# Layer 1's attention probabilities divided by GpSimd, a shorter routing sequence, and a new order of steps

## The chip, the cores and the metric

The kernel runs as one program on 8 cores of one Trainium2 chip. The batch of 16 sequences of 256 tokens is split over the cores, two sequences for each; the cores exchange nothing. The metric is the device time of the slowest core in microseconds. A core has five engines that run side by side, each with an instruction queue of its own that is worked off strictly in order: TensorE (PE; its weight loads are PEld), VectorE (DVE), ScalarE (ACT), GpSimd (POOL) and SyncE (SP), which only issues DMAs here. An engine waits for another on semaphores.

## The reference

Two post-norm transformer layers on x of 16 x 256 x 128:

```
x = layernorm(x + attn0(x));  x = layernorm(x + ffn0(x))
x = layernorm(x + attn1(x));  x = layernorm(x + ffn1(x))

attn1: scores = q k^T / 8 + bias[bucket(k - q)]      16 heads of 64, 256 keys
       out    = softmax(scores) v @ o_w^T
ffn1:  scores = sigmoid(x gate_w^T)                  16 experts
       inds   = top_k(scores + expert_bias, 8)
       comb   = scores[inds] / sum(scores[inds]) * 2.826      0 where not picked
       y      = sum_e comb_e * down_e(silu(gate_e x) * up_e x)  +  the shared expert
```

attn0 is attention in windows of 64 tokens with 16 memory keys, behind an RMS norm. ffn0 is a gated FFN whose inputs and weights are rounded in blocks of 16 to an FP4 grid.

## The kernel before, in words

All activations stay on the core. A token tile is 128 tokens, a sequence is two of them. Layer 1's attention runs over 16 groups of two heads: 2 sequences x 2 halves x 4 pairs. Each pair goes through these steps, all written in one function that emits every engine's instructions:

- `qk1`, `v1`: projections on PE, as three fp32r products of high and low parts (lines 550 to 552).
- `S1`: scores on PE (L735). DVE adds the bias, writes `e` and takes the row maximum (L1078).
- `E1`: ACT takes the exponential in place and sums each row (L948).
- `D1`: DVE inverts the sums (L1086) and multiplies the four 128x256 pieces of `e` by them (L1090), two pieces for each head.
- `T1`: PE transposes `e` (L751), ACT copies the result to `pT` (L915).
- `V1`: PE multiplies by `v1` (L769), ACT copies to `oT` (L959). `P1` is the output projection (L678).

`e` and `pT` have two buffers each, so that two pairs are under way. In the same stretch of time run the second sequence's ffn0 (steps `qx`, `xq`, `gate`, `upper`, `qh`, `hT`, `down`) and the preparation of the expert weights (`we`: ACT makes the high part, L883, POOL the low part, L1266). The raw weights of layer 1 are treated so before (`w1`, L872 and L1261).

The expert stage takes each of 17 experts for each sequence: gate and up products (`up`, L550 to L552), SiLU on ACT (L977), product on DVE (L1196), the routing weight spread over 128 partitions by a matmul with `pick` (`cb`, L824), another product on DVE (L1210), split into high and low part (`hi`: ACT L986, POOL L1298), and down products (`dn`, L835 to L837). The routing weights come from `gates` (PE), an exponential (ACT) and 18 small DVE operations in six steps (`route`, L1156 to L1181). Each of them waits until the one ahead of it is complete. `combT` then transposes the three bf16 parts of the result (L790).

What sets the order: each engine walks one list, `plan`, and emits its own part of each step. The list is the steps sorted by the numbers in `TIMETABLE`; one kind of step has one row, in which the n-th number is the place of its n-th step. A step's place therefore orders it on all engines at once. SP issues its DMAs in the order in which they are written. `line` (L563, then ACT L892) is a matmul that makes the position bias from `onehot` and `emb`; both arrive by DMA (L491, L492). `mem` is a set of four copies on POOL.

Of the kernel before, what the change touches and what calls it, by code (L numbers as in the profile page):

```python
# [7 lines left out]
F32R = mybir.dt.float32r  # L8
# [8 lines left out]
P = 128  # L17
# [12 lines left out]
MASKED = -1e30  # L30

# [23 lines left out]
TOP = 8  # L55
ROUTE_SCALE = 2.826
PARTS = 3
# [49 lines left out]
def all_steps():  # L107
# [6 lines left out]
    def each(many, count=None):  # L114
# [19 lines left out]
        "combT": each(seqs), "cb": [x for x in experts if x[1] < EXPERTS and x[1] % 2 == 0], "up": experts, "mix": experts,  # L134
# [8 lines left out]
    "rms": (0, 16),  # L143
    "scale": (1, 25),
    "mem": (4, 47),
# [15 lines left out]
    "gate": (95, 96, 150, 152),  # L161
    "upper": (99, 100, 157, 158),
    "qh": (104, 105, 106, 109, 110, 111, 116, 117, 160, 162, 164, 165, 168, 169, 173, 174),
    "hT": (124, 125, 183, 184),
    "down": (126, 187),
    "norm_ffn0": (127, 189),
    "line": (26,),
# [13 lines left out]
    "gates": (253, 319),  # L181
    "route": (251, 257, 268, 275, 279, 280, 320, 328, 340, 342, 357, 358),
    "combT": (285, 371),
# [3 lines left out]
    "mix": (296, 297, 305, 307, 309, 317, 318, 326, 334, 335, 345, 346, 353, 361, 368, 372, 373, 382, 392, 393, 394,  # L187
# [8 lines left out]
}  # L196

# [1170 lines left out]
```

## Time and profile before

| | us |
|---|---|
| median of 2 runs | 235.45 (230.8 and 240.11) |
| the profiled execution, its own time | 227.89 |
| its span on core 3, the slowest | 226.1 (all cores 221.1 to 226.1) |
| PE busy in the span | 201.5 (89%) |
| DVE busy | 162.4 (72%) |
| ACT busy | 147.2 (65%) |
| POOL busy | 78.8 (35%) |

The span is the time from the first to the last instruction of a core; the execution's own time is 1.8 us longer. A busy share is an average over stages with different limits. On the time axis of the span, the first layer takes up to about 84 us, layer 1's attention with the second sequence's ffn0 lies from 84 to 173 us, and the experts run from there to 222.4 us. Busy time of PE is the union of the matmuls' durations; a matmul of 256 columns is shown for 0.28 us, while the next one starts 0.12 us after it. A short wait can so be hidden in what looks busy.

### The profile page before, as it was taken

How to read it: one execution, taken by the hardware profiler on the slowest of the kernel's cores; microseconds unless marked ns; L12 is line 12 of the kernel's file. 1: busy time of each engine (PE TensorE's matmuls, PEld its weight loads, DVE VectorE, ACT ScalarE, POOL GpSimd, SP SyncE). 2: the span in 40 equal slices, each digit the busy share in tenths (PEclk: the TensorE clock that was granted, in tenths of full speed). 3: DMA queues.
4: the chain of work that ended last, by engine and by line, in shares of the span. 5: the costliest groups of instructions: out<-in, count | busy, mean ns of one | idle time of the engine just before them, and what ended most of it. 6: DMA issues, size and time to landing. Idle time of an engine off the chain costs nothing.

```text
span 226.1 us, 5298 instructions; the slowest of 8 cores (221.1 to 226.1 us)
## 1 busy us (share of the span) xinstructions
PE 201.5 (89%) x1835; PEld 164.5 (73%) x1835; DVE 162.4 (72%) x557; ACT 147.2 (65%) x401; POOL 78.8 (35%) x102
## 2 busy tenths in 40 slices
PE   7797998998988969899999999989779998999980
PEld 6677688977756857566767578766548997999970
DVE  0434898669778469899979778888861786876844
ACT  2445847446796415897669998597878394575640
POOL 1154300750440922001331632203102763574871
PEclk9997999999999999999999999999997999999998
DMA  5897198998100017000000536000000000000001
GB/s 113 162 176 167 22 114 222 199 201 160 27 3 0 3 12 291 1 3 0 0 4 0 124 124 188 12 0 3 3 0 0 0 3 1 3 0 1 3 1 46
DMA packets 9594, 13.53 MB, mean 60 GB/s; under 512 B 2480, under 2 KB 7056, under 8 KB 9568
## 3 DMA queue, kind: packets, MB, share of 16 engines
q1 hardware_dynamic: 9280, 12.67, 26.1%
q10 hardware_dynamic: 288, 0.52, 1.1%
q8 instruction: 15, 0.25, 0.4%
q14 instruction: 11, 0.09, 0.1%
HBM read 12.41 MB, written 0.79 MB: 58 GB/s over the span
## 4 chain that ended last, share of the span: by engine, by line
PE 50%; ACT 19%; DVE 14%; issue 7%; DMA 4%; SPq 3%; POOL 2%; DVEq 0%; POOLq 0%; ACTq 0%
ACT e L948 8%; PE shared L678 7%; DMA raw<-in_w_qkv 4%; PE outs L656 4%; PE shared L550 3%; DVE e L1090 3%; DVE e L1078 3%; PE shared L552 3%; PE shared L551 3%; ACT pT L915 3%; PE turned L639 3%; PE scores L550 2%; PE scores L552 2%; PE scores L551 2%; PE scores L735 2%
## 5 line engine op out<-in xcount | busy, mean ns | idle before, releaser
L948 ACT ACTIVATE e<-e,neg_max 128x256 f32<-128x256 f32 x64 | 31.8, 502 | 4.2 <-DVE neg_max L1078 4.2
L915 ACT ACTIVATE pT<-turned 128x512 f32<-128x512 f32 (+1 forms) x48 | 26.1, 593 | 7.1 <-PE turned L751 5.4
L1298 POOL TENSOR_TENSOR h_lo<-pT,h_hi 128x256 fp32r<-128x256 f32 x34 | 24.5, 737 | 14.5 <-ACT h_hi L986 14.0
L1078 DVE CUSTOM_DVE_ANT_0 e<-scores,bias 128x256 f32<-128x256 f32 x64 | 23.2, 419 | 3.8 <-PE scores L735 3.1
L550 PE MATMUL shared<-xT_hi,w_hi 128*128 128x256 f32 x64 | 20.5, 321 | 3.9 <-DVE xT_lo L1031 1.2
L1090 DVE TENSOR_SCALAR e<-e,inv_sum 128x256 f32<-128x256 f32 x64 | 20.5, 362 | 1.1
L751 PE MATMUL turned<-ident,e 128*128 128x128 f32 x128 | 17.8, 278 | 2.4 <-DVE e L1090 1.7
L986 ACT ACTIVATE h_hi<-pT 128x256 fp32r<-128x256 f32 x34 | 13.6, 417 | 8.9 <-DVE pT L1210 6.5
L1266 POOL TENSOR_TENSOR w_lo<-raw,w_hi 128x384 fp32r<-128x384 f32 x8 | 7.9, 1006 | 31.9 <-ACT w_hi L883 31.9
L552 PE MATMUL shared<-xT_hi,w_lo 128*128 128x256 f32 x64 | 18.8, 293 | 0.0
L551 PE MATMUL shared<-xT_lo,w_hi 128*128 128x256 f32 x64 | 18.7, 292 | 0.0
L751 PEld LDWEIGHTS turned<-ident,e 128*128 128x128 f32 x128 | 14.1, 141 | 6.2 <-DVE e L1090 4.1
L735 PE MATMUL scores<-kT,qT 64*128 64x256 f32 x128 | 18.1, 401 | 0.3 <-DVE neg_max L1078 0.2
L550 PEld LDWEIGHTS shared<-xT_hi,w_hi 128*128 128x128 f32 x64 | 12.9, 202 | 7.1 <-issue 1.5
L678 PE MATMUL shared<-w_out,oT 128*128 128x128 f32 x128 | 15.7, 277 | 1.2 <-ACT oT L918 0.8
L769 PE MATMUL outs<-pT,v 128*64 128x256 f32 x128 | 16.3, 392 | 0.3 <-ACT pT L915 0.3
L678 PEld LDWEIGHTS shared<-w_out,oT 128*128 128x128 f32 x128 | 14.8, 192 | 2.2 <-DVE resid L1094 1.0
L895 ACT ACTIVATE qT<-shared 128x256 f32<-128x256 f32 x20 | 7.7, 383 | 12.6 <-PE shared L552 12.4
L735 PEld LDWEIGHTS scores<-kT,qT 64*128 64x128 f32 x128 | 11.2, 186 | 3.8 <-issue 2.6
L1210 DVE TENSOR_TENSOR pT<-e,outs 128x256 f32<-128x256 f32 x32 | 12.4, 417 | 1.5 <-PE outs L824 0.4
L1196 DVE TENSOR_TENSOR e<-e,scores 128x256 f32<-128x256 f32 x21 | 8.5, 419 | 7.0 <-ACT e L977 6.8
L1266 POOL TENSOR_TENSOR experts_lo<-raw,experts_hi 128x384 fp32r<-128x384 f32 x9 | 8.8, 1003 | 13.1 <-ACT experts_hi L883 13.1
(199 smaller groups left out, 566.5 us busy)
## 6 DMA issues: line engine op xcount, KB each, us to landing
bias<-line_scratch SPq DMA_DIRECT2D x8, 384.0 KB, 12.6
raw<-in_w_qkv SPq DMA_DIRECT2D x10, 256.0 KB, 8.9
raw<-in_experts SPq DMA_DIRECT2D x3, 576.0 KB, 5.6
raw<-in_experts SPq DMA_DIRECT2D x2, 768.0 KB, 5.7
w_out<-in_w_out SPq DMA_DIRECT2D x2, 512.0 KB, 5.5
raw<-in_w_qkv ACTq DMA_DIRECT2D x2, 256.0 KB, 5.5
line_scratch<-ffn_hT SPq DMA_DIRECT2D x1, 511.0 KB, 9.0
pick<-in_pick SPq DMA_DIRECT2D x1, 320.0 KB, 5.8
```

The source lines that it names most:

```text
L550: pe.matmul(out, a_hi[:, a_cols], b_hi[:, b_cols], start=True, stop=False)
L551: pe.matmul(out, a_hi[:, a_cols], b_lo[:, b_cols], start=False, stop=False)
L552: return pe.matmul(out, a_lo[:, a_cols], b_hi[:, b_cols], start=False, stop=True)
L678: mm = pe.matmul(bank[:, 0:P], oT[:, t % QT, c, :], tile_of(w_out, c), start=(c == 0), stop=(c == 2 * PAIRS - 1))
L735: mm = pe.matmul(scores[:, par, qt * SEQ:(qt + 1) * SEQ], qT[r, half, pair, q0:q0 + P], kT[r, half, pair, k0:k0 + SEQ], start=True, stop=True)
L751: mm = pe.transpose(tile_of(turned, c), e[:, b, q:q + P], ident[:, :])
L915: act.activation(pT[0:rows, b, part], turned[0:rows, part], ACT.Copy).then_inc(ready.sem, 1)
L948: ins = act.activation(part, part, ACT.Exp, bias=neg_max[:, b, c:c + 1], scale=-1.0, accum_out=prob_sum[:, b, c:c + 1])
L1078: dve.tensor_tensor_reduce(e[:, b, c * SEQ:(c + 1) * SEQ], scores[:, par, qt * SEQ:(qt + 1) * SEQ], bias[:, half * HALF + 2 * pair + par, ...
L1090: ins = dve.tensor_scalar(part, part, inv_sum[:, b, c:c + 1], None, ALU.mult)
L1266: pool.tensor_tensor(lo, raw[:, src], hi.bitcast(F32), ALU.subtract).then_inc(w1_ready.sem, 1)
L1298: pool.tensor_tensor(h_lo[:, g % RING, :], h[:, g % 3 * SEQ:(g % 3 + 1) * SEQ], h_hi[:, g % RING, :].bitcast(F32), ALU.subtract).then_inc( ...
```

## The change

1. In `D1` DVE keeps the reciprocal. The 64 multiplications of `e` by it move to POOL.
2. `route` has 13 operations for each sequence. Maximum and replacement of the two tiles are issued in pairs, so that one does not wait for the one just ahead of it; the comparison with the picked entries and the multiplication are one operation, as are the two scalings at the end.
3. The result is split into two fp32r parts instead of three bf16 parts. `combT` transposes fp32 and `cb` multiplies in fp32r.
4. `pick` is read as 80x16 and widened by a broadcast in the matmul. Its DMA of 320 KB, issued behind the weights' DMAs, becomes one of 5 KB issued ahead of them, plus a small cast on POOL.
5. The numbers in `TIMETABLE` are all new.

```diff
-    "mem": (4, 47),
+    "mem": (1, 6),
-    "S0": (15, 24, 31, 36, 67, 76, 94, 98),
+    "S0": (17, 24, 34, 46, 61, 72, 89, 94),
-    "line": (26,),
-    "w1": (64, 91, 92, 93, 119, 120),
+    "line": (20,),
+    "w1": (63, 64, 117, 118, 120, 150),
...
@@ D1 on DVE
                         dve.reciprocal(inv_sum[:, b, two], prob_sum[:, b, two]).then_inc(inverse1.sem, 1)
-                        dve.wait_ge(*inverse1.after(step, par + 1))
-                        for c in (2 * par, 2 * par + 1):
-                            part = e[:, b, c * SEQ:(c + 1) * SEQ]
-                            ins = dve.tensor_scalar(part, part, inv_sum[:, b, c:c + 1], None, ALU.mult)
-                        ins.then_inc(probs1.sem, 1)
@@ D1 on POOL
+                elif kind == "D1":
+                    b = shifted1.number[("S1", *at)] % 2
+                    for par in range(2):
+                        pool.wait_ge(*inverse1.after(step, par + 1))
+                        for c in (2 * par, 2 * par + 1):
+                            part = e[:, b, c * SEQ:(c + 1) * SEQ]
+                            ins = pool.tensor_scalar(part, part, inv_sum[:, b, c:c + 1], None, ALU.mult)
+                        ins.then_inc(probs1.sem, 1)
+                elif kind == "pick":
+                    pool.wait_ge(route_loaded, 48)
+                    pool.tensor_copy(pick[:, :], pick_in[:, :]).then_inc(pick_ready, 1)
@@ route on DVE
                         for t in range(QT):
-                            part, top = slice(t * EXPERTS, (t + 1) * EXPERTS), slice(t * TOP, (t + 1) * TOP)
-                            chained(dve.max(best[:, s, top], select[:, s, part]))
-                            chained(dve.match_replace(left[:, s, part], best[:, s, top], select[:, s, part], MASKED))
+                            stepped(dve.max(best[:, s, top[t]], select[:, s, part[t]]))
+                        for t in range(QT):
+                            settled(QT - 1)
+                            stepped(dve.match_replace(left[:, s, part[t]], best[:, s, top[t]], select[:, s, part[t]], TAKEN))
+                        settled()
                     elif n == 2:
-                        chained(dve.tensor_tensor(taken[:, s, :], left[:, s, :], select[:, s, :], ALU.not_equal))
-                        chained(dve.tensor_tensor(picked[:, s, :], score[:, s, :], taken[:, s, :], ALU.mult))
+                        chained(dve.scalar_tensor_tensor(picked[:, s, :], left[:, s, :], TAKEN, score[:, s, :], ALU.is_equal,
+                                                         ALU.mult))
...
                     elif n == 4:
-                        for m, (whole, after) in enumerate(((scaled, rest), (rest, rest2), (rest2, None))):
-                            part = parts[:, s * QT:(s + 1) * QT, m * EXPERTS:(m + 1) * EXPERTS]
-                            chained(dve.tensor_copy(part, by_tile(whole)))
-                            if after is not None:
-                                chained(dve.tensor_tensor(by_tile(after), by_tile(whole), part, ALU.subtract))
+                        hi, lo = (parts[:, s * QT:(s + 1) * QT, m * EXPERTS:(m + 1) * EXPERTS] for m in range(PARTS))
+                        chained(dve.tensor_copy(hi.bitcast(F32R), by_tile(scaled)))
+                        chained(dve.tensor_tensor(lo.bitcast(F32R), by_tile(scaled), hi, ALU.subtract))
@@ cb on PE
-                        mm = pe.matmul(comb_of(s, n + m), pick[:, (n + m) * P:(n + m + 1) * P], combT[:, cols], start=True,
+                        mm = pe.matmul(comb_of(s, n + m), pick[:, n + m:n + m + 1].broadcast_to([ROUTED, P]), combT[:, cols], start=True,
                                        stop=True)
```

Three places show what the new order does. First PE near the start of the program, behind the first scores of layer 0 (`mask`, then `kT,qT`). Before:

```order
L618 MATMUL scores<-mask,ident 128x320 x2
L626 MATMUL scores<-kT,qT 64x80 x16
L550 MATMUL shared<-xT_hi,w_hi 128x256
L551 MATMUL shared<-xT_lo,w_hi 128x256
L552 MATMUL shared<-xT_hi,w_lo 128x256
```

The same place of the changed kernel, whose line numbers are 3 lower here:

```order
L615 MATMUL scores<-mask,ident 128x320 x2
L623 MATMUL scores<-kT,qT 64x80 x16
L560 MATMUL shared<-ffn_wT,emb 16x511
L547 MATMUL shared<-xT_hi,w_hi 128x256
L548 MATMUL shared<-xT_lo,w_hi 128x256
```

The matmul of `line`, which reads `onehot` (in `ffn_wT`) and `emb`, now stands ahead of the projections of the second half's heads. Before it stood behind four of them and the next scores.

Second POOL in the middle of layer 1's attention, where the expert weights' low parts are made. Before:

```order
L1271 TENSOR_TENSOR rstd<-var_eps,minus_half 128x2
L1266 TENSOR_TENSOR experts_lo<-raw,experts_hi 128x384 x9
L1266 TENSOR_TENSOR w_lo<-raw,w_hi 128x384
L1271 TENSOR_TENSOR rstd<-var_eps,minus_half 128x1 x2
L1266 TENSOR_TENSOR w_lo<-raw,w_hi 128x384 x7
```

And of the changed kernel:

```order
L1280 TENSOR_TENSOR rstd<-var_eps,minus_half 128x2
L1267 TENSOR_SCALAR e<-e,inv_sum 128x256 x12
L1275 TENSOR_TENSOR experts_lo<-raw,experts_hi 128x384 x4
L1267 TENSOR_SCALAR e<-e,inv_sum 128x256 x4
L1275 TENSOR_TENSOR experts_lo<-raw,experts_hi 128x384
L1267 TENSOR_SCALAR e<-e,inv_sum 128x256 x4
L1275 TENSOR_TENSOR experts_lo<-raw,experts_hi 128x384
```

The multiplications stand between the low parts, in one queue with them.

Third DVE at the end of layer 1's attention. Before, the routing operations were spread over four places between the last pairs; this is one of them:

```order
L1086 RECIPROCAL inv_sum<-prob_sum 128x2
L1090 TENSOR_SCALAR e<-e,inv_sum 128x256 x2
L1171 RECIPROCAL inv_total<-total 128x2
L1172 TENSOR_TENSOR picked<-picked,inv_total 128x32
L1174 TENSOR_SCALAR scaled<-picked 128x32
L1078 ISA e,neg_max<-scores,bias 128x256
```

In the changed kernel the whole sequence stands behind the last pair's reciprocals:

```order
L1087 RECIPROCAL inv_sum<-prob_sum 128x2 x2
L1152 TENSOR_SCALAR one_plus<-e_neg 128x32
L1153 RECIPROCAL score<-one_plus 128x32
L1154 TENSOR_TENSOR select<-score,expert_bias 128x32
L1161 MAX best<-select 128x8 x2
L1164 MATCH_REPLACE left<-best,select 128x16 x2
L1167 SCALAR_TENSOR_TENSOR picked<-left,score 128x32
L1169 TENSOR_REDUCE total<-picked 128x2
L1171 RECIPROCAL inv_total<-total 128x2
L1172 SCALAR_TENSOR_TENSOR scaled<-picked,inv_total 128x32
L1178 CAST parts<-scaled 128x2x16
L1179 TENSOR_TENSOR parts<-scaled,parts 128x2x16
```

No score operation of a pair has a routing operation ahead of it any more.

## Rows read from the trace of the kernel before

**Rows 1.** Core 3's span and clock.
```profile
core 3: 226.1 us, clock 0.981
```

**Rows 2.** Busy us of PE, PEld, DVE, ACT, POOL by stretch; then PEclk, DMA.
```profile
84.00:110.00 26.00, 24.12 (x158) 17.27 (x159) 24.26 (x92) 20.19 (x62) 5.00 (x5) 1.00 0.19 67
110.00:136.00 26.00, 24.49 (x184) 18.11 (x184) 20.93 (x93) 21.90 (x72) 8.73 (x10) 1.00 0.19 55
136.00:150.00 14.00, 12.86 (x108) 10.44 (x106) 12.23 (x53) 10.71 (x35) 2.78 (x4) 1.00 0.27 81
150.00:173.00 23.00, 20.22 (x140) 14.45 (x138) 15.76 (x75) 19.02 (x57) 4.00 (x4) 0.93 0.00 1
```

**Rows 3.** Chain of waits in order of time: start us, us, what.
```profile
127.37 3.95 ACT e L948 x16
...
160.55 0.62 DVE e L1090 x2
...
168.44 0.63 DVE e L1090 x2
```

**Rows 4.** DVE groups: line, op, shapes, count | busy us, mean ns | idle before.
```profile
L1090 DVE TENSOR_SCALAR e<-e,inv_sum 128x256 f32<-128x256 f32 x64 | 20.5, 362 | 1.1
...
L1086 DVE RECIPROCAL inv_sum<-prob_sum 128x2 f32<-128x2 f32 x32 | 5.1, 160 | 1.5 <-ACT e L948 1.3
```

**Rows 5.** PE's waits from 84 to 182 us: total, times, longest.
```profile
PE turned L751 <- DVE e L1090: 1.7, 2, 1.1
```

**Rows 6.** POOL groups, the same columns as rows 4.
```profile
L1298 POOL TENSOR_TENSOR h_lo<-pT,h_hi 128x256 fp32r<-128x256 f32 x34 | 24.5, 737 | 14.5 <-ACT h_hi L986 14.0
...
L1266 POOL TENSOR_TENSOR w_lo<-raw,w_hi 128x384 fp32r<-128x384 f32 x8 | 7.9, 1006 | 31.9 <-ACT w_hi L883 31.9
...
L1251 POOL COPY kT<-mem_k 128x128 f32<-128x128 f32 x8 | 2.0, 294 | 4.5 <-DMA mem_k<-in_mem_k 4.5
...
L1235 POOL MEMSET ffn_wq<- 32x128 f32 x2 | 0.3, 199 | 0.1
```

**Rows 7.** Timeline of POOL and of DVE near 136 us: start, us, instruction.
```profile
133.84 2.92 POOL L1266 TENSOR_TENSOR experts_lo<-raw,experts_hi 128x384 fp32r<-128x384 f32 x3 [5.57 <-ACT experts_hi L883]
...
135.81 1.10 DVE L1090 TENSOR_SCALAR e<-e,inv_sum 128x256 f32<-128x256 f32 x1
```

**Rows 8.** Stretches around two idle times of PE, columns of rows 2.
```profile
17.00:19.00 2.00, 0.69 (x4) 0.48 (x4) 1.93 (x7) 1.50 (x3) 1.74 (x2) 1.00 1.20 220
19.00:21.00 2.00, 2.00 (x11) 2.00 (x12) 0.29 (x4) 0.69 (x3) 0.69 (x1) 0.58 0.68 218
...
167.00:169.00 2.00, 0.89 (x6) 0.57 (x6) 1.60 (x7) 1.22 (x5) 0.00 (x0) 1.00 0.00 0
...
171.00:173.00 2.00, 2.00 (x11) 1.59 (x12) 0.33 (x1) 1.90 (x3) 1.00 (x1) 0.52 0.00 0
```

**Rows 9.** The instructions on `ffn_wT`: its DMA's issue, and the time to landing.
```profile
L492 SPq DMA_DIRECT2D ffn_wT<-in_onehot x1: 421/421/421, 12.1 to 12.1; - x1
...
DMA to landing us min/median/max: 7.9/7.9/7.9
```

**Rows 10.** PE's timeline near the start.
```profile
16.11 0.78 PE L626 MATMUL scores<-kT,qT 64*64 64x80 f32 x32
18.07 0.39 PE L550 MATMUL shared<-xT_hi,w_hi 128*128 128x256 f32 x1 [1.17 <-ACT v L901]
...
23.05 0.45 PE L618 MATMUL scores<-mask,ident 128*128 128x320 bf16 x2
...
24.14 1.02 PE L563 MATMUL shared<-ffn_wT,emb 32*16 32x511 f32 x2
```

**Rows 11.** Chain of waits near 60 us, columns of rows 3.
```profile
60.28 1.56 ACT w_hi L872 x3
```

**Rows 12.** DVE's timeline: the second sequence's routing, first and last operation.
```profile
184.66 0.18 DVE L1156 TENSOR_SCALAR one_plus<-e_neg 128x32 f32<-128x32 f32 x1 [0.38 <-ACT e_neg L963]
...
196.32 0.18 DVE L1179 CAST parts<-rest 128x32 bf16<-128x32 f32 x1
```

**Rows 13.** Matmuls of `cb`: ns min/median/max, first and last start us.
```profile
L824 PE MATMUL outs<-combT,pick x32: 270/273/285, 176.2 to 215.4; 80*128 80x256 bf16 x32
```

More of the change, by code:

```diff
@@ L30 @@
 MASKED = -1e30
+TAKEN = -3e38
 WIN = 64
@@ L56 @@
 ROUTE_SCALE = 2.826
-PARTS = 3
+PARTS = 2
 SPLIT = PARTS * EXPERTS
@@ L133, in all_steps @@
         "we": each(range(ALL)), "turn2": each(seqs), "gates": each(seqs), "route": each(seqs, ROUTE_STEPS),
-        "combT": each(seqs), "cb": [x for x in experts if x[1] < EXPERTS and x[1] % 2 == 0], "up": experts, "mix": experts,
+        "combT": each(seqs), "pick": [()], "cb": [x for x in experts if x[1] < EXPERTS and x[1] % 2 == 0], "up": experts, "mix": experts,
         "hi": experts, "dn": experts, "yT": each(seqs), "y": each(seqs), "norm_ffn1": each(seqs),
@@ L142 @@
 TIMETABLE = {
-    "rms": (0, 16),
-    "scale": (1, 25),
-    "mem": (4, 47),
+    "rms": (0, 15),
+    "scale": (2, 18),
+    "mem": (1, 6),
     "turn0": (5, 33),
[14 rows of a table removed]
[L161 to L166, printed above, removed]
-    "line": (26,),
[13 rows of a table removed]
-    "gates": (253, 319),
-    "route": (251, 257, 268, 275, 279, 280, 320, 328, 340, 342, 357, 358),
-    "combT": (285, 371),
[3 rows of a table removed]
-    "mix": (296, 297, 305, 307, 309, 317, 318, 326, 334, 335, 345, 346, 353, 361, 368, 372, 373, 382, 392, 393, 394,
[8 rows of a table removed]
[14 rows of a table added]
+    "gate": (93, 95, 152, 153),
+    "upper": (96, 97, 158, 159),
+    "qh": (98, 102, 103, 104, 106, 107, 108, 114, 160, 161, 162, 170, 171, 172, 175, 177),
+    "hT": (122, 123, 185, 186),
+    "down": (124, 189),
+    "norm_ffn0": (125, 193),
+    "line": (20,),
[13 rows of a table added]
+    "gates": (278, 329),
+    "route": (275, 280, 281, 282, 283, 284, 338, 339, 346, 359, 367, 368),
+    "combT": (294, 381),
+    "pick": (276,),
[3 rows of a table added]
+    "mix": (297, 298, 299, 305, 317, 318, 323, 331, 332, 334, 350, 351, 356, 358, 360, 365, 366, 379, 382, 383, 386,
[8 rows of a table added]
 }
@@ L281, in network @@
         gate_w, expert_bias = sb("gate_w", [P, EXPERTS]), sb("expert_bias", [P, EXPERTS])
-        combT = sb("combT", [ROUTED, TOKENS], BF16)
+        combT = sb("combT", [ROUTED, TOKENS], F32R)
         RC = QT * EXPERTS
-        e_neg, one_plus, score, select, left, taken, picked, scaled, rest, rest2 = (
-            sb(n, [P, SEQS, RC]) for n in ("e_neg", "one_plus", "score", "select", "left", "taken", "picked", "scaled",
-                                           "rest", "rest2"))
+        e_neg, one_plus, score, select, left, picked, scaled = (
+            sb(n, [P, SEQS, RC]) for n in ("e_neg", "one_plus", "score", "select", "left", "picked", "scaled"))
         best = sb("best", [P, SEQS, QT * TOP])
         total, inv_total = sb("total", [P, SEQS, QT]), sb("inv_total", [P, SEQS, QT])
-        parts = sb("parts", [P, TILES, ROUTED], BF16)
+        parts = sb("parts", [P, TILES, ROUTED])
+        pick_in, pick = sb("pick_in", [ROUTED, EXPERTS]), sb("pick", [ROUTED, EXPERTS], F32R)
         silu, prod = e[:, 0, 0:3 * SEQ], e[:, 1, 0:3 * SEQ]
@@ L316, in network @@
         w2_hi, w2_lo = (sb(x, [P, E_FIRST * E_COLS], F32R) for x in ("experts_hi", "experts_lo"))
-        pick = sb("pick", [ROUTED, EXPERTS * P], BF16)
         h_hi, h_lo = sb("h_hi", [P, RING, SEQ], F32R), sb("h_lo", [P, RING, SEQ], F32R)
@@ L513, in _ @@
             for to, src in ((gate_w[:, :], d["gate_w"]),
-                            (expert_bias[:, :], d["expert_bias"].unsqueeze(0).broadcast_to([P, EXPERTS]))):
+                            (expert_bias[:, :], d["expert_bias"].unsqueeze(0).broadcast_to([P, EXPERTS])),
+                            (pick_in[:, :], d["pick"])):
                 sp.dma_start(to, src).then_inc(route_loaded, 16)
@@ L526, in _ @@
                 sp.dma_start(raw[:, chunk_cols(k)], d["experts"][:, first * E_COLS:end * E_COLS]).then_inc(we_loaded[k], 16)
-            sp.wait_ge(*normed.after(("norm_ffn0", SEQS - 1)))
-            sp.dma_start(pick[:, :], d["pick"]).then_inc(route_loaded, 16)
             for s in range(SEQS):
@@ L965, in _ @@
                     s = at[0]
-                    act.activation(combT[:, s * SEQ:(s + 1) * SEQ], bank.bitcast(BF16)[0:ROUTED, 0:SEQ], ACT.Copy)\
+                    act.activation(combT[:, s * SEQ:(s + 1) * SEQ], bank[0:ROUTED, 0:SEQ], ACT.Copy)\
                        .then_inc(read.sem, 1)
@@ L999, in chained, with settled @@
                 ins.then_inc(route_steps, 1)
-                dve.wait_ge(route_steps, route_count)
+            def settled(back=0):
+                dve.wait_ge(route_steps, route_count - back)
                 dve.sem_inc(passed, 1)
+            def chained(ins):
+                stepped(ins)
+                settled()
             for step in plan:
@@ L1333 @@
     row = np.arange(ROUTED)[:, None]
-    picked = (row < SPLIT) & (row % EXPERTS == np.arange(EXPERTS * P)[None, :] // P)
+    picked = (row < SPLIT) & (row % EXPERTS == np.arange(EXPERTS)[None, :])
     experts = np.stack([with_shared(L1_ffn_w_gate, L1_ffn_shared_gate_w), with_shared(L1_ffn_w_up, L1_ffn_shared_up_w),
@@ L1351 @@
         "w_out_1": rows_to_columns(lay(L1_attn_o_w, 1, 0)),
-        "pick": picked.astype(ml_dtypes.bfloat16),
+        "pick": picked.astype(np.float32),
         "gate_w": lay(L1_ffn_gate_w, 1, 0),
```

21 lines of the change are left out of this document (11 added, 10 removed), and 72 rows, old and new, of the table TIMETABLE.

## The prediction, written before the changed kernel was run

> **What bounds the kernel now.** I read the cores' spans first: core 3 is the slowest, at 226.1 us [rows 1]. Then the busy times by stretch. PE is busy over 85% of every stretch of layer 1's attention, but no engine fills it: from 84 to 110 us DVE is as full as PE (24.3 and 24.1 of 26 us), from 110 to 136 us ACT has 21.9, and from 150 to 173 us none is full [rows 2]. Queues are in order, so the question is who is late where. The chain of waits answers: between 103 and 136 us it is made of ACT's exponentials, of which the piece at 127.37 is one, and between 142 and 169 us nearly all of DVE, with the multiplications by the inverse sums as its largest single part [rows 3]. PE waits for these twice, 1.7 us in total [rows 5].
>
> What can be won there at most: PE's idle time is 1.9 + 1.5 + 1.1 + 2.8 = 7.3 us over the four stretches [rows 2]. To it comes a loss that is counted as busy. At 167 to 169 us PE does 0.89 us of work in 2, and right after that the granted clock is 0.52, that is 1.2 GHz instead of 2.4 [rows 8]. It lasts from about 169.5 to 173 us, and half of these 3.5 us, some 1.7 us, is loss. Together 9.0 us is the ceiling.
>
> **The change, part by part.**
>
> *Multiplications off DVE.* 64 instructions, 20.5 us busy [rows 4]; two in a row take 0.62 us [rows 3], so the queue gives back 32 x 0.62 = 20 us. The 32 reciprocals (5.1 us) [rows 4] stay. DVE's load over 84 to 173 us, the sum of the four stretches, falls from 73.2 us [rows 2] to about 53 in 89 us; PE, with 81.7 busy, and ACT, with 71.8, stay as they are. The ceiling is thus PE's, and where ACT sets the chain (110 to 136 us, PE idle 1.5 us) nothing is to be had. That leaves 9.0 - 1.5 = 7.5 us. I take two thirds, **-5.0 us**, since the in-order coupling to ACT remains (ACT is 19.0 of 23 us busy in the last stretch); bounds 0 and -9.0.
>
> *What POOL pays.* The trace has no one-input multiplication on POOL. The rows around it: a copy of 128x128 takes 294 ns, the two-input subtraction of 128x256 takes 737 ns, of 128x384 1006 ns, a small memset 199 ns [rows 6]. Taking the memset as the fixed part, the copy's 95 ns for 128 columns gives 390 ns for 256; the upper bound is 737. The multiplication reads one tensor and a column, so it is nearest to the copy; I take **0.48 us** for the column and the arithmetic. 64 x 0.48 = 31 us beside 20.5 us that POOL does now from 84 to 173 us [rows 2] is 51 of 89 us: room is there. A pair then takes 4 x 0.48 = 1.9 us on POOL instead of 1.2 us on DVE, 0.7 us later to its transposes. A pair comes about every 89/16 = 5.6 us and two are under way, so I count nothing for it. If that cover is gone, it costs up to 16 x 0.7 = 11 us; the rival below has it. The Trainium skill (GPSIMD Engine Reference, 4.1 Engine selection) calls one-input work on GpSimd roughly line-rate and two-input work about twice as slow as on VectorE; by its 1.03 cycles per element at 1.2 GHz the 256 columns would take 0.22 us beside the fixed part, an estimate near my lower end.
>
> *The two engines in each other's way.* POOL works from 133.84 to 136.76 us; a multiplication on DVE that starts at 135.81 takes 1.10 us, where the mean is 0.36 [rows 4, 7]. It ends 0.15 us after POOL does. The Trainium skill (SBUF — State Buffer, Who interferes with whom) says that a VectorE instruction in a 2-port mode, or with two SBUF inputs, shares an exclusive lock with a GpSimd instruction that reads SBUF, and that the loser blocks fully; the row agrees with that. It speaks against this change: POOL will be busy for over half of the stage instead of a quarter. But what stays on DVE there reads scores, turned or shared from PSUM. Of the rest, ffn0's rounding steps, the normalisation and routing, I count some 30 instructions; half of them meeting a multiplication, for half its 0.48 us, is 15 x 0.24 = 3.6 us of DVE, which now has 20 us to spare. On the path I take **+0.4 us**, between 0 and 3.6.
>
> *`line` moved forward.* It needs `onehot`, issued at 12.1 us and 7.9 us under way, so there at 20.0 [rows 9]. Before, PE went on at 18.07, 1.2 us after the scores [rows 10]. Now all of PE's queue stands behind `line` until 20.0. After a gap of 1.3 us at 17 to 19 us the clock was 0.58 in the next 2 us [rows 8]; four projections, which took 18.07 to 23.05 us, then the scores and `line` were done at 25.1 [rows 10]. The same work from 20.0: `line` 1.0, projections 5.0 minus 0.5 us of waits in them, scores 0.7 gives 26.2. Hence **+1.2 us**, with bounds -0.3 (full clock throughout, four projections in 2.8 us) and +2.9 (1.9 us of added idle time, and 1.0 more at 1.2 GHz).
>
> *ACT's three casts of `w1`* stand on the chain at 60.28 with 1.56 us, ahead of ffn0's first gate [rows 11]. Two of the six casts now come ahead of that, three only after the last output copies of layer 0's attention. I take half, **-0.8 us**; bounds 0 and -1.6.
>
> *Routing.* 18 operations become 13. The second sequence's lasts from 184.66 to 196.50 between expert work [rows 12], at about 0.33 us each; five fewer are 1.7 us of DVE. DVE isn't full there, so **-0.7 us**; bounds 0 and -1.7. The first sequence's sequence, 13 x 0.33 = 4.3 us, now lies bare behind the last pair on DVE, beside two transposes, three gate-and-up products and two value products on PE, about 6 us: covered.
>
> *fp32r for the routing weights.* 32 matmuls of 256 columns show 273 ns in bf16 [rows 13] and 0.28 us in fp32r. Four transposes in fp32 cost a little more. **+0.2 us**; bounds 0 and +0.6. The `pick` DMA, its cast and the earlier `mem` copies have no one waiting for them: 0.
>
> Sum: -5.0 + 0.4 + 1.2 - 0.8 - 0.7 + 0.2 = -4.7 us. Against the profiled execution's 227.9 us this is **223.2 us**, 2.1% less. The two runs shown lie 1.3% and 5.4% above that execution (their median 235.45, 3.3% above). A new run will probably lie above its own profiled one too, so I set the time somewhat higher, **224.5 us**.
>
> **The rivals.**
>
> 1. *ACT and PE take over at once.* ACT's 71.8 us stay and its queue mixes exponentials, copies and expert casts; freeing DVE only lets DVE wait longer. For it: the chain at 103 to 136 us is ACT already. Against: from 142 to 169 us the chain is DVE. Only the low-clock loss of 1.7 us and half of routing would go, and `line` costs 1.2: 227.9 - 1.7 - 0.7 + 1.2 = 226.7, with the usual surplus of a run 228. Chance 0.26.
> 2. *Everything fits.* PE's idle time in the stage goes nearly whole, -8, and `line` costs nothing: 227.9 - 8 - 0.8 - 0.7 = 218.4. Chance 0.12. The changed order would have to be good on all engines.
> 3. *POOL becomes the late one; slower.* POOL's multiplications cost 0.74 us like the two-input operation, 47 + 20.5 = 68 of 89 us, in one queue with low parts that wait for ACT's casts (31.9 us of idle time behind ACT) [rows 6] and behind DVE's lock. A pair then reaches its transposes 3.0 - 1.2 = 1.8 us later. If half of the pairs are bare: 8 x 1.8 = 14 us against -5.0: 227.9 + 14 - 5 = 237; if a third, 232.6. It decides from about 0.6 us per multiplication with half of the pairs bare, where the 5 us are used up. For it: the queue order, with low parts directly ahead of multiplications. Against: two pairs are under way, and POOL idles for 68 us of the stage now. Chance 0.12.
>
> The forecast itself has 0.50: 220 to 227 us.
>
> **How the numbers follow.** About 2% is what a measurement of this kernel can tell from no change. The likeliest case gives 224.5. The range goes from 218 (case 2) to 233 (case 1 with a run's surplus, and the beginning of case 3); what is left out is most of case 3 and a surplus as large as that of the higher run shown. Faster by over 2%: case 2 and most of the forecast, 0.12 + 0.42 = 0.54. Within 2%: the rest of the forecast and nearly all of case 1, 0.33. Slower: case 3 and a little of the others, 0.13.
>
> **What would show each step.** POOL's multiplication near 0.48 us, and POOL busy some 110 us in all. DVE busy near 140 us. No PE wait of over 0.5 us for POOL's `e`. Layer 1's attention about 84 us long instead of 89, with PE busy over 95% and no 1.2 GHz stretch at its end. PE idle until 20.0 us ahead of `line`. Near 60 us no casts between the exponentials and the table load. The prediction is wrong if PE waits for `e` in most pairs, if the chain of waits in the attention turns from DVE to ACT without the stage getting shorter, or if layer 0 loses over 3 us to its new order.

## The result, and the profile of the changed kernel

The changed kernel takes 252.76 us (median of 11 runs, 249.36 to 256.82), the kernel before 230.05 us (median of 10, 226.89 to 240.11). The ratio is 1.10, with an interval of 1.09 to 1.11: slower by a tenth, where 2% faster was forecast. Some executions of every kernel are some per cent longer, with a lower granted clock on one die; the ratios leave these out, the medians do not. The profiled execution takes 250.68 us, its span is 248.9 us on core 7 (before: 226.1 on core 3 [rows 1]).

The page of the changed kernel: busy times, the share of each engine in the chain of waits, and the groups that answer to [rows 4, 5, 6].

```profile
PE 214.5 (86%) x1835; PEld 176.4 (71%) x1835; DVE 142.8 (57%) x483; ACT 148.5 (60%) x401; POOL 136.8 (55%) x167
...
PE 48%; POOL 24%; DVE 10%; issue 5%; ACT 4%; SPq 4%; DMA 3%; POOLq 0%; DVEq 0%
...
L1267 POOL TENSOR_SCALAR e<-e,inv_sum 128x256 f32<-128x256 f32 x64 | 58.5, 934 | 11.4 <-DVE inv_sum L1087 11.4
...
L1307 POOL TENSOR_TENSOR h_lo<-pT,h_hi 128x256 fp32r<-128x256 f32 x34 | 24.2, 732 | 17.6 <-ACT h_hi L982 17.5
L748 PE MATMUL turned<-ident,e 128*128 128x128 f32 x128 | 21.0, 297 | 12.3 <-POOL e L1267 12.3
```

DVE is relieved as planned, from 162.4 to 142.8 us. POOL has the work instead, at 934 ns for one multiplication, where DVE needed 362, and POOL, 2% of the chain of waits before, is now 24% of it. Its two-input subtraction (L1307) costs what it did before [rows 6]: the one-input multiplication is the dearer of the two.

Layer 1's attention, the stretch that answers to [rows 2] (busy us of PE, PEld, DVE, ACT, POOL, each with its count; granted clock; DMA share; GB/s), and what PE and DVE waited for in it (us in total, times, longest). The first line is the same stretch of the kernel before:

```profile
87.00:173.70 86.70, 79.86 (x571) 58.23 (x569) 71.15 (x302) 71.16 (x220) 19.96 (x21) 0.98 0.13 41
```

```profile
91.00:193.00 102.00, 85.74 (x573) 62.05 (x572) 52.37 (x234) 72.51 (x221) 78.53 (x86) 0.91 0.09 28
```

```profile
PE turned L748 <- POOL e L1267: 12.3, 14, 1.1
...
DVE e L1079 <- PE scores L732: 19.6, 9, 5.1
DVE inv_sum L1087 <- ACT e L944: 13.3, 12, 3.6
```

The stage goes from 86.7 to 102.4 us. No engine is full in it: POOL has 78.5 of 102. But PE waits 14 times for POOL's `e`, 12.3 us in total, where it waited twice for DVE's [rows 5]. The longer waits of DVE and ACT fit that, since only two pairs can be under way. PE's idle time in the stage grows from 6.8 to 16.3 us, 9.4 us more; the other 5.9 us are the same matmuls at a lower clock, 0.91 instead of 0.98 on average. The chain of waits in the middle of the stage (start us, us, what) and POOL's own timeline show the same place from two sides:

```profile
134.68 7.22 POOL e L1267 x8
141.90 3.85 POOL experts_lo L1275 x4
145.75 3.60 POOL e L1267 x4
149.35 0.96 POOL experts_lo L1275
150.31 3.61 POOL e L1267 x4
...
153.96 0.67 PE turned L748 x4
```

```profile
134.68 7.22 POOL L1267 TENSOR_SCALAR e<-e,inv_sum 128x256 f32<-128x256 f32 x8 [3.39 <-DVE inv_sum L1087]
```

A pair is 3.6 us on POOL. From 134.68 to 153.92 us POOL is never idle, and 4.8 us of that are low parts of expert weights that stand ahead of multiplications in its queue. POOL can idle elsewhere (11.4 us behind `inv_sum`) and still be the late one here.

The loss has three places. The attention has 15.7 us of it. Its first scores start at 91.0 us instead of 87.1, so layer 0 has 3.9 us between the two slowest cores; by the medians of the eight cores it is more, 5.4 us (84.4 to 89.8). The experts take 50.2 us instead of 47.1 on core 7, which is a matter of the clock (granted clock from 196 to 240 us, cores 7 and 2, columns as above):

```profile
core 7: us, PE busy (x) PEld busy (x) DVE busy (x) ACT busy (x) POOL busy (x), PEclk, DMA share, GB/s
196.00:240.00 44.00, 44.00 (x333) 44.00 (x332) 28.68 (x90) 26.62 (x71) 24.95 (x36) 0.81 0.01 1
```

```profile
core 2: us, PE busy (x) PEld busy (x) DVE busy (x) ACT busy (x) POOL busy (x), PEclk, DMA share, GB/s
196.00:240.00 44.00, 40.49 (x331) 39.18 (x329) 31.65 (x101) 25.09 (x67) 26.50 (x38) 1.00 0.00 1
```

Four cores (0, 1, 6, 7) have 0.81 there and four have 1.00. Core 2 ends its experts in 46.0 us; its span is 243.0. The same four cores have 0.81 from 160 to 184 us already, so this begins within the attention. The third place is not in every execution: the one of 249.36 us has a mean clock of 0.946 or more on each core, and is nearly as slow without it.

In layer 0 there is a stop that none of the kernel's own dependences explains. PE's timeline, and three stretches of 2 us around it:

```profile
43.35 0.69 PE L623 MATMUL scores<-kT,qT 64*64 64x80 f32 x25
47.34 0.54 PE L623 MATMUL scores<-kT,qT 64*64 64x80 f32 x7 [3.29 <-issue]
```

```profile
44.00:46.00 2.00, 0.05 (x1) 0.00 (x0) 0.03 (x1) 0.00 (x0) 0.00 (x0) 1.00 1.09 207
48.00:50.00 2.00, 2.00 (x10) 2.00 (x10) 1.78 (x4) 1.04 (x3) 0.00 (x0) 0.50 1.04 178
50.00:52.00 2.00, 2.00 (x12) 2.00 (x11) 0.00 (x0) 0.60 (x2) 1.84 (x2) 0.50 0.62 114
```

PE stands still for 3.3 us in the middle of 32 equal matmuls, with no semaphore that it waits for, while the DMA share is above 1. After it the clock is at 0.50 for two stretches. Seven of the eight cores stop at this same matmul for 3.3 to 3.6 us, core 4 for 1.65. Four cores have a smaller one as well, 0.6 to 2.0 us near 35 us. At the large stop, on every core one packet of 16 KB on the instruction queue is under way, and PE goes on 1.35 to 1.55 us after that packet ends: on core 7 it moves from 44.5 to 45.9 us and PE goes on at 47.3.

The kernel before has stops too: 0.6 to 3.3 us near 32 to 36 us, on five cores, at a matmul of `outs` (L656). They end 0.85 to 1.4 us after such a packet.

The transfers come from SP (start us, us, DMAs); of the changed kernel first, then of the one before:

```profile
20.38 0.66 SPq L502 DMA_DIRECT2D line_scratch<-ffn_hT  x1
...
31.64 7.49 SPq L513 DMA_DIRECT2D bias<-line_scratch  x8
```

```profile
25.82 0.66 SPq L501 DMA_DIRECT2D line_scratch<-ffn_hT  x1
...
35.27 7.32 SPq L512 DMA_DIRECT2D bias<-line_scratch  x8
```

Because `line` comes earlier, so does its store, and the eight loads of the position bias behind it start 3.6 us earlier.

### The profile page after: what moved, and what is told of

It is laid out like the page before. It is cut to its first block, busy times and chain, and to the rows that moved or that the text cites. A ratio compares the mean times of both kernels' runs of the same rounds, so it can differ in the third digit from the quotient of the medians.

```text
span 248.9 us, 5276 instructions; the slowest of 8 cores (242.8 to 248.9 us)
## 1 busy us (share of the span) xinstructions
PE 214.5 (86%) x1835; PEld 176.4 (71%) x1835; DVE 142.8 (57%) x483; ACT 148.5 (60%) x401; POOL 136.8 (55%) x167
## 4 chain that ended last, share of the span: by engine, by line
PE 48%; POOL 24%; DVE 10%; issue 5%; ACT 4%; SPq 4%; DMA 3%; POOLq 0%; DVEq 0%
POOL e L1267 18%; PE shared L675 5%; PE outs L653 3%; DMA ffn_wT<-in_onehot 3%; POOL experts_lo L1275 3%; PE shared L547 3%; PE turned L636 3%; PE scores L547 3%; PE scores L549 3%; PE scores L548 3%; PE scores L732 2%; ACT e L944 2%; PE shared L549 2%; PE shared L548 2%; PE turned L748 2%
## 5 line engine op out<-in xcount | busy, mean ns | idle before, releaser
L1267 POOL TENSOR_SCALAR e<-e,inv_sum 128x256 f32<-128x256 f32 x64 | 58.5, 934 | 11.4 <-DVE inv_sum L1087 11.4
L1307 POOL TENSOR_TENSOR h_lo<-pT,h_hi 128x256 fp32r<-128x256 f32 x34 | 24.2, 732 | 17.6 <-ACT h_hi L982 17.5
L748 PE MATMUL turned<-ident,e 128*128 128x128 f32 x128 | 21.0, 297 | 12.3 <-POOL e L1267 12.3
L748 PEld LDWEIGHTS turned<-ident,e 128*128 128x128 f32 x128 | 15.0, 148 | 18.7 <-POOL e L1267 17.3
L732 PE MATMUL scores<-kT,qT 64*128 64x256 f32 x128 | 19.4, 424 | 0.2 <-DVE neg_max L1079 0.2
L675 PE MATMUL shared<-w_out,oT 128*128 128x128 f32 x128 | 17.8, 302 | 0.8 <-ACT oT L914 0.8
L675 PEld LDWEIGHTS shared<-w_out,oT 128*128 128x128 f32 x128 | 17.2, 218 | 1.1 <-DVE resid L1090 1.0
L766 PE MATMUL outs<-pT,v 128*64 128x256 f32 x128 | 17.3, 415 | 0.0
L1280 POOL TENSOR_TENSOR rstd<-var_eps,minus_half 128x1 f32<-128x1 f32 (+1 forms) x12 | 7.3, 615 | 13.7 <-DVE var_eps L1103 13.6
L973 ACT ACTIVATE e<-scores 128x256 f32<-128x256 f32 x23 | 8.7, 384 | 8.7 <-PE scores L549 8.6
L766 PEld LDWEIGHTS outs<-pT,v 128*64 128x64 f32 x128 | 9.0, 146 | 6.9 <-issue 2.8
```

The lines of the kernel that those rows point to most:

```text
L675: mm = pe.matmul(bank[:, 0:P], oT[:, t % QT, c, :], tile_of(w_out, c), start=(c == 0), stop=(c == 2 * PAIRS - 1))
L732: mm = pe.matmul(scores[:, par, qt * SEQ:(qt + 1) * SEQ], qT[r, half, pair, q0:q0 + P], kT[r, half, pair, k0:k0 + SEQ], start=True, stop=True)
L748: mm = pe.transpose(tile_of(turned, c), e[:, b, q:q + P], ident[:, :])
L766: mm = pe.matmul(outs[par * HD:(par + 1) * HD, b, 0:SEQ], v1[:, s * QT + kt, half, k * HD:(k + 1) * HD], pT[:, b, keys], start=(kt == 0), ...
L1267: ins = pool.tensor_scalar(part, part, inv_sum[:, b, c:c + 1], None, ALU.mult)
L1307: pool.tensor_tensor(h_lo[:, g % RING, :], h[:, g % 3 * SEQ:(g % 3 + 1) * SEQ], h_hi[:, g % RING, :].bitcast(F32), ALU.subtract).then_inc( ...
```

## The experiments

Theory A (price): a multiplication by a column is dear on POOL, and that carries the loss in the attention. Theory B (order): the new list of steps doesn't suit the engines, whoever multiplies. Theory C (contention): POOL and DVE slow each other. For layer 0: the earlier bias DMAs make the stop (D), or it goes with the place in the program alone. Ratios are to the kernel before, on the same chip; the medians of that kernel in the three groups of runs were 227.78, 229.02 and 229.62 us.

**1. The operations by themselves.** The network is left out; POOL does one operation after another on constants, alone and then beside DVE.

```diff
+            for w in (128, 256, 512):
+                for _ in range(3):
+                    one(pool.tensor_scalar(a[:, 0:w], a[:, 0:w], inv[:, 0:1], None, ALU.mult))
...
+                    one(pool.tensor_copy(c[:, 0:w], a[:, 0:w]))
...
+            for _ in range(8):
+                one(pool.tensor_scalar(a[:, 0:256], a[:, 0:256], inv[:, 0:1], None, ALU.mult))
```

> Leaves out the whole network: only single operations on constants, each waiting for the one before; first 9 on VectorE alone, then 21 on GpSimd alone, then 8 GpSimd multiplications beside 16 VectorE operations with two SBUF inputs. Price theory: GpSimd's tensor_scalar by a column costs 0.93 us for 128x256 also when VectorE is idle, about twice that for 512 columns, and a multiplication with a broadcast operand costs about 0.62 us for 256 columns, 1.2 for 2 x 256. Contention theory: alone it costs 0.4 to 0.5 us, and 0.93 only beside VectorE.

Groups of its trace (busy us, mean ns, idle before):

```profile
L297 POOL TENSOR_SCALAR a<-a,inv 128x256 f32<-128x256 f32 x8 | 8.0, 1002 | 0.8
L284 POOL TENSOR_SCALAR a<-a,inv 128x512 f32<-128x512 f32 x3 | 4.7, 1565 | 0.3
L293 POOL TENSOR_TENSOR a<-a,inv 128x512 f32<-128x512 f32 x3 | 3.1, 1040 | 0.2
L284 POOL TENSOR_SCALAR a<-a,inv 128x256 f32<-128x256 f32 x3 | 2.8, 924 | 0.3
L293 POOL TENSOR_TENSOR a<-a,inv 128x256 f32<-128x256 f32 x3 | 1.8, 613 | 0.2
L284 POOL TENSOR_SCALAR a<-a,inv 128x128 f32<-128x128 f32 x3 | 1.8, 605 | 8.8 <-DVEq L264 8.6
L290 POOL COPY c<-a 128x256 f32<-128x256 f32 x3 | 1.2, 401 | 0.2
```

Alone it is 924 ns, in the kernel 934: the price is the operation's own. Beside DVE operations with two inputs in SBUF it is 1002, 8% more; C is out as a main cause. The same product written as a two-input operation, the column spread by a stride of zero, takes 613 ns, and two pieces at once 1040.

**2. Only the multiplications moved to POOL, old order.**

```diff
@@ before, D1 on DVE
-                            ins = dve.tensor_scalar(part, part, inv_sum[:, b, c:c + 1], None, ALU.mult)
...
@@ before, D1 on POOL
+                            ins = pool.tensor_scalar(part, part, inv_sum[:, b, c:c + 1], None, ALU.mult)
```

> The kernel before with one edit: the 64 multiplications on GpSimd, in the old order with the old routing. Price theory (0.93 us each, 3.6 us for a pair against 1.2, GpSimd late in its queue): attention 12 to 20 us longer, 240 to 250 us in all. Order theory (the new timetable is what costs): within 3 us of the kernel before, 227 to 233.

247.98 us, ratio 1.094 (1.084 to 1.105); the attention takes 106.6 us. This one part makes nearly the whole loss in the old order too.

**3. The changed kernel, with the multiplications back on DVE.**

```diff
@@ changed, D1 on DVE
+                            ins = dve.tensor_scalar(part, part, inv_sum[:, b, c:c + 1], None, ALU.mult)
...
@@ changed, D1 on POOL
-                            ins = pool.tensor_scalar(part, part, inv_sum[:, b, c:c + 1], None, ALU.mult)
```

> The changed kernel with one part undone: the multiplications back on VectorE, with the new order, the short routing and the two fp32r parts. Price theory: the attention is back at about 89 us, 228 to 235 us in all, since layer 0 still loses about 4 us. Order theory: it stays above 240.

237.05 us, ratio 1.045 (1.037 to 1.053), the attention 92.9 us: between what A and B led to expect. So B has a share: the new order is no good for DVE's multiplications, and layer 0's loss stays. By itself this run would not say what the new order costs with POOL fast enough; the next does.

**4. The changed kernel, with one two-input operation for two pieces.**

```diff
@@ changed, D1 on POOL
-                        for c in (2 * par, 2 * par + 1):
-                            part = e[:, b, c * SEQ:(c + 1) * SEQ]
-                            ins = pool.tensor_scalar(part, part, inv_sum[:, b, c:c + 1], None, ALU.mult)
-                        ins.then_inc(probs1.sem, 1)
+                        part = e[:, b, 2 * par * SEQ:(2 * par + 2) * SEQ].rearrange("p (c k) -> p c k", k=SEQ)
+                        pool.tensor_tensor(part, part, inv_sum[:, b, 2 * par:2 * par + 2].unsqueeze(2).broadcast_to([P, 2, SEQ]),
+                                           ALU.mult).then_inc(probs1.sem, 1)
```

> The changed kernel with GpSimd's multiplication written as tensor_tensor with a broadcast operand, one instruction for two pieces (32 of 2 x 256 columns). Price theory, by the 0.62 us that such a product of 256 columns takes in ffn0: 1.2 us for two pieces instead of 1.8, so the attention falls by about a third of the loss or more, 239 to 246 us in all. Order theory: no change from the changed kernel, 250 to 253.

```profile
L1266 POOL TENSOR_TENSOR e<-e,inv_sum 128x512 f32<-128x512 f32 x32 | 33.2, 1060 | 18.2 <-DVE inv_sum L1087 18.1
```

231.89 us, ratio 1.016 (1.005 to 1.028), the attention 84.3 us. A pair is 2.1 us on POOL instead of 3.6. That takes 18 us out of the attention; it is more than expected. Same order, same engine, same arithmetic: A is shown, and B is left with layer 0.

**5. Layer 0 in the old order, otherwise as 4.** The first 133 places of the list are those of the kernel before.

```diff
-    "S0": (17, 24, 34, 46, 61, 72, 89, 94),
+    "S0": (15, 24, 31, 36, 67, 76, 94, 98),
...
-    "line": (20,),
+    "line": (26,),
```

> The run with the broadcast product on GpSimd (1.016), with the first 133 places of the timetable as in the kernel before and the rest in the new order. Theory that layer 0's new order costs the remaining time (line waits for its DMA, and PE stops for 3.3 us at 44 us while the DMA engines are over full): 4 to 6 us less than that run, 226 us, ratio 0.98 to 0.995. Theory that the remaining loss is in the attention or the experts: no change from 1.016.

225.23 us, ratio 0.980 (0.966 to 0.994), as expected: what kernel 4 still lost lies in layer 0.

**6. The bias DMAs later, otherwise as 4.** SP waits for the second sequence's output projection of layer 0 before it issues them.

```diff
             sp.wait_ge(line_stored, 16)
+            sp.wait_ge(*bank_full.after(("P0", 1)))
             for b in range(SKEW):
...
```

> The run with the broadcast product on GpSimd and the new order throughout (1.016), with the eight DMAs of the position bias (3 MB) held back until layer 0's second output projection, about 50 us. Theory that PE's stop of 3.3 us without a releaser near 44 us is an instruction fetch behind these DMAs: the stop shrinks below 1 us on all cores and the run gets 2 to 4 us shorter, ratio 1.00. If the stop stays at 3.3 us at the same instruction, the DMAs are not what it waits for.

223.85 us, ratio 0.979 (0.972 to 0.986). The bias DMAs are now issued from 50.68 us on, and the stop at the scores is gone on all eight cores (small ones of 0.65 to 1.48 us near 35 us remain on three). The gain, 3.7%, is more than the 2 to 4 us expected. The instruction queue's packet now moves from 40.9 to 41.8 us on core 3, at a DMA share of 0.03, and PE does not stop. The attention:

```profile
86.20:170.60 84.40, 77.50 (x574) 57.42 (x574) 52.94 (x233) 70.89 (x222) 52.92 (x54) 1.00 0.11 34
```

```profile
PE turned L749 <- POOL e L1267: 1.3, 3, 0.6
```

**7. The changed kernel as it is, with that wait alone.** The edit is that of 6.

> The changed kernel as it was (GpSimd's tensor_scalar, 0.93 us each), with the bias DMAs held back until layer 0's second output projection. Both parts of my account add: layer 0 gives back 3 to 5 us, the attention stays about 15 us too long, ratio 1.07 to 1.085. If the stop in layer 0 had caused the low clock later on, more comes back, 1.05.

243.6 us, ratio 1.065 (1.055 to 1.074). It gives back 3.7% or 8.5 us, more than the stop's 3.3 and a little more than expected. Between the slowest cores of the two profiled executions, layer 0 is 5.5 us shorter and the stage behind the attention 4.3 us (from 193 to 233 us all eight cores have 1.00, where four had 0.81), while the attention is 2.6 us longer. The clock is not all of the difference: beside the execution of 249.36 us, whose cores had no low clock either, this kernel's median is still 5.8 us less. Against 6, which differs by the form of the multiplication alone, it is slower by 0.086 of the time of the kernel before, 19.7 us: the price once more.

**8. The kernel before, with that wait.** Same edit.

> The kernel before with that one edit, the bias DMAs held back until the second output projection. Fetch theory: the stops at L656 near 36 us, up to 3.3 us on some cores, vanish; 0 to 2 us less in all, ratio 0.99 to 1.00. Otherwise the same as before, 1.00.

228.89 us, ratio 0.994 (0.989 to 1.000). The stops of the old order stay, against what was expected: 0.2 to 3.0 us near 33 to 36 us on six cores. Weight DMAs are under way there, not those of the bias. They end 1.0 to 1.5 us after a packet of the instruction queue, as the stop of the new order does. So D, in its words on the bias, holds for the stop of the new order only; what the two have in common is that packet amid full transfers.

**9. Layer 0 old and the bias DMAs later.** Kernel 5 with the edit of 6.

> The run with the broadcast product and the old first 133 places (0.980), with the bias DMAs held back as well. In the kernel before that edit gave 0.994; fetch theory: the stop near 34 us in this order stays, since the weights' DMAs are under way there, so 0 to 1 us, ratio 0.975 to 0.980.

226.46 us, ratio 0.993 (0.985 to 1.002): a miss. The two edits don't add; stops of 0.8 to 2.2 us near 34 us stay on all cores. The interval overlaps that of 5, and the medians (226.46 beside 229.62) are 1.4% apart, so whether the wait does harm here is open.

**10. Kernel 4 with the whole order of before.** Broadcast multiplication and new routing stay; the bias DMAs are not held back.

```diff
-    "mem": (1, 6),
+    "mem": (4, 47),
-    "S0": (17, 24, 34, 46, 61, 72, 89, 94),
+    "S0": (15, 24, 31, 36, 67, 76, 94, 98),
...
```

> The whole change except the order, with the broadcast product on GpSimd: old timetable, short routing, fp32r parts. Theory that the order was drawn for multiplications on GpSimd and matters: 228 to 233 us, ratio 1.00 to 1.02, against 0.980 with the new order from the attention on. Theory that only GpSimd's price matters: 0.98 here as well.

228.68 us, ratio 0.996 (0.991 to 1.001). Kernel 4, which differs by the order alone, has 1.016: as it stands, the new order costs 2% even with POOL fast enough, and layer 0 has it (first scores at 89.9 us in the median of the cores, here 85.3). Behind layer 0 the new order gains a little: kernel 5, which differs from this one only there, has 0.980, and in the profiled executions its stretch from the first scores to the end is some 0.8 us shorter. Kernel 6 differs in two things, the order and the wait, so its 1.7% cannot be put down to the order.

**11. Routing, the two parts and `pick` alone,** on the kernel before.

```diff
+TAKEN = -3e38
-PARTS = 3
+PARTS = 2
...
-        combT = sb("combT", [ROUTED, TOKENS], BF16)
+        combT = sb("combT", [ROUTED, TOKENS], F32R)
```

> The kernel before with the short routing, the two fp32r parts and the small pick alone: multiplications on VectorE, old order. All theories: about 1 us less than the kernel before, ratio 0.99 to 1.00. If fp32r parts, the broadcast in the weight load or the routing cost something, it is above 1.01.

226.56 us, median of 4 runs (222.61 to 227.64), beside 229.02: about 1% less. These runs give no interval.

Kernel 10 is this one with the multiplications on POOL, two pieces at once; nothing else differs. So the two show what relieving DVE is worth in the old order. From the first scores to the last value product this kernel takes 83.2 to 83.3 us on all eight cores, kernel 10 84.3 to 84.5, the kernel before 84.7 where its clock is 1.00 and 86.2 on the four cores where it is 0.98. The rest of the span is 52.6 to 53.5 us here and 51.9 to 52.0 in kernel 10. PE waits 1.4 us for DVE's multiplications here and 3.3 us for POOL's there. The rows of the slowest cores, this kernel's and then kernel 10's (matmuls with ns min/median/max, first and last start us; PE's wait):

```profile
L732 PE MATMUL scores<-kT,qT x128: 376/376/480, 89.9 to 165.5; 64*128 64x256 f32 x128
L766 PE MATMUL outs<-pT,v x128: 379/379/431, 103.8 to 173.1; 128*64 128x256 f32 x128
...
PE turned L748 <- DVE e L1091: 1.4, 3, 0.8
```

```profile
L732 PE MATMUL scores<-kT,qT x128: 376/376/481, 90.7 to 166.8; 64*128 64x256 f32 x128
L766 PE MATMUL outs<-pT,v x128: 379/379/430, 105.3 to 175.0; 128*64 128x256 f32 x128
...
PE turned L748 <- POOL e L1266: 3.3, 6, 1.0
```

Relieving DVE brings nothing that shows; the shorter routing alone has the shortest attention of all these kernels.

**12. Kernel 6 with `line` behind the next projections and scores.**

```diff
-    "S0": (17, 24, 34, 46, 61, 72, 89, 94),
+    "S0": (17, 23, 34, 46, 61, 72, 89, 94),
...
-    "line": (20,),
+    "line": (24,),
```

> The run with the broadcast product and the later bias DMAs (0.979), with line moved behind the second scores of layer 0 instead of ahead of the second half's projections. Theory that PE's queue stands behind line until its DMA lands near 20 us: PE goes on before 19 us and 1 to 2 us are won, ratio 0.970 to 0.976. Theory that the projections wait for their own weights' DMA there anyway: no change, 0.979.

222.51 us, ratio 0.973 (0.964 to 0.983), the fastest of all, ahead of both kernels. The stretches behind the first scores, of kernel 6 and then of this one:

```profile
17.00:19.00 2.00, 0.09 (x5) 0.06 (x2) 1.94 (x5) 0.50 (x1) 1.66 (x3) 0.99 1.15 220
19.00:21.00 2.00, 2.00 (x3) 0.32 (x4) 1.97 (x6) 0.14 (x1) 0.66 (x1) 0.50 0.70 239
21.00:23.00 2.00, 2.00 (x10) 2.00 (x11) 0.76 (x1) 1.01 (x3) 0.00 (x0) 0.50 0.09 15
```

```profile
17.00:19.00 2.00, 1.81 (x39) 1.46 (x39) 1.97 (x4) 1.48 (x4) 1.67 (x2) 1.00 1.13 212
19.00:21.00 2.00, 1.31 (x8) 0.85 (x8) 1.93 (x6) 1.09 (x4) 1.32 (x2) 1.00 0.70 266
```

PE is idle and then at 1.2 GHz in the one, at work at 2.4 GHz in the other. That this shortens the run is not shown: the ratios are 0.6% apart with intervals that overlap, and layer 0's fourth scores start at 29.0 to 33.9 us in kernel 6 and at 30.5 to 32.7 here (medians 30.7 and 31.0). The latest core is 1.2 us earlier, but the median of the cores' spans is 219.2 us there and 219.5 here.

## Why the prediction was wrong

**The step that failed is "What POOL pays".** It took 0.48 us for a multiplication, between 0.39 and 0.737; it is 0.93 us, beyond the upper end. The error was one of choice: the operation was thought nearest to a copy, and a two-input operation was taken as a ceiling. Neither holds, by kernel 1: copy 401, column spread in a two-input operation 613, one-input multiplication 924 ns for the same 256 columns. From 128 to 256 and 512 columns it goes 605, 924, 1565, some 2.5 ns for each further column, where the two-input form goes 613 to 1040 from 256 to 512, 1.7 ns. The Trainium skill (GPSIMD Engine Reference, 4.1 Engine selection), whose rule for one-input work the prediction had beside its estimate, calls such work roughly line-rate; the trace disagrees for this operation by its 924 ns, and the measurement decides. The bound from both sides was too narrow in the one direction that mattered: operations of another kind don't bound a price.

**The consequence counted at 0 was the whole case.** The text named what the lost cover would cost, and rival 3 had the mechanism: multiplications in one queue with low parts, PE late for most pairs. Its turning point of 0.6 us does not follow from its own terms: with half of the pairs bare, 5 us are used up when a pair comes 5/8 = 0.63 us later, which is (1.2 + 0.63)/4 = 0.46 us for a multiplication, less than the 0.48 us that the forecast took. The forecast thus stood on the rival's edge. The runs bound the real point: at 0.53 us for a piece the attention takes 84.3 us and PE waits for `e` three times, at 0.93 us it takes 102 to 107. Rival 3's own time, 232.6 to 237, fell short of 252.8 in part because its price (0.74) did: with 0.93 and half of the pairs bare it gives 242, and layer 0 and the clock are the rest. At 0.93 us a pair is 3.6 us on POOL instead of 1.2 on DVE, 2.4 us later; 16 pairs make 38 us, and the attention lost 15.7, of which 9.4 are idle time of PE and most of the rest is its lower clock; so about two fifths of it was bare.

**The two engines in each other's way**: +0.4, between 0 and 3.6. POOL's multiplication is 934 ns in the kernel and 924 alone, and DVE's score operation takes 420 ns beside the busier POOL, where it took 419. A small term, as predicted.

**Multiplications off DVE**: -5.0. DVE's busy time came out at 142.8, as said (near 140). The gain in time did not come: no run shows one. With POOL fast enough the attention takes 84.4 us instead of 86.7 (experiment 6), but kernel 11, with the multiplications on DVE, has an attention as short (83.2 beside 84.0 us, to the last value product). The relief counts only within the new order (92.9 us with the multiplications on DVE, 84.3 with them on POOL at 0.53 us), and the old order reaches as much with them on DVE. The step took PE's idle time for what the relief could win; of it, PE waited only 1.7 us for these multiplications.

**`line` moved forward**: +1.2 (the step's own figures, 26.2 against 25.1, make 1.1). PE waits until 18.5 us (kernel 6: 18.97) for `onehot`, not until 20.0, since its DMA is issued earlier too, at 10.8 us instead of 12.1, and is at 1.2 GHz for some 4 us after it. The mechanism is there; its size is open, as experiment 12 shows 1.3 us between medians and nothing by the median core. What the step did not see is the second effect of the same move: SP's DMAs of the bias, behind `line` in the program, are earlier as well and meet a full set of transfers; the 3.3 us stop and the low clock behind it are the larger part of what layer 0 lost. The prediction had set "if layer 0 loses over 3 us" as a sign against it; it came.

**ACT's three casts**: in the changed kernel the chain from 55.7 to 67.6 us has no ACT step, as predicted; what that is worth was not measured by itself. **Routing and fp32r**: -0.7 + 0.2; experiment 11 has about -1%, some 2.5 us, without an interval. Its attention alone is 1.5 us shorter than that of the kernel before at the same clock, so here the terms were too small. The `cb` matmul in fp32r shows 284 ns in kernel 6 (predicted 0.28 us) against 276 in bf16 before, on average.

**Forecast sum and experiment 6.** The sum was -2.1%; kernel 6, which is the changed kernel with POOL's piece at 0.53 us and no stop in layer 0, measures 0.979. That the figures meet is luck. By place, the profiled executions have 0.9 us less before the attention (86.2 against 87.1), where +0.4 was predicted, 2.3 less in it, where 4.6 was, and 1.2 less in the experts (45.9 against 47.1), where 0.5 was. And the 2.3 us are not the relief's, by experiment 11.

**Open.** What PE stops for. That it is an instruction fetch held up by full transfers fits everything seen: the packet of the instruction queue, PE going on 1.35 to 1.55 us after it on all eight cores, the same pattern in the old order's stops near 36 us, and no stop there in kernel 6, where the packet moves at a DMA share of 0.03. It stays inferred, as no run changed the fetch alone. Why four cores have a clock of 0.81 in the changed kernel: seen, not explained. It comes without the stop and the stop without it: kernel 4's profiled execution has the stop on all cores and no 0.81 behind the attention, and one execution of kernel 6, whose profile has no such stop, has two cores at a mean of 0.85. And experiment 9.

## What to carry to other kernels

Before an operation is moved to another engine, get the price of that very form there: a short run of the operation by itself costs little and would have decided this case, while the nearest rows of other forms did not bound it. On GpSimd the multiplication by a column was cheaper here as a two-input operation with the column spread by a zero stride, and cheapest with two pieces at once (520 ns for 256 columns, against 924). Before an engine is relieved, ask how long the bottleneck really waits for it: PE waited 1.7 us for these multiplications, and taking them off DVE won nothing that shows. When a step moves forward, follow everything that it releases, DMAs above all, to where these land, and look for a stop of the engines there.

## What the runs showed of the hardware that was not expected

- GpSimd's multiplication of 128x256 fp32 by a column takes 924 ns, by a constant 850, but 613 as a two-input operation with a spread column, and 401 as a copy. DVE needs 352 ns for the same multiplication.
- Beside DVE operations with two SBUF inputs, which take 503 ns there, it is 8% slower (1002 ns).
- PE can stop for 3.3 us in mid-sequence with no wait in the trace, at the same instruction on every core, while the DMA share is above 1; it goes on 1.35 to 1.55 us after a 16 KB packet of the instruction queue. Moving the DMAs, which PE does not depend on there, removes the stop.
- Four cores of one execution ran 44 us of dense matmuls at a granted clock of 0.81, four at 1.00, with the same program: 50.2 us on core 7 against 46.0 on core 2 for the experts.
